# When the gathers of a tile may begin, in a two-layer graph network kernel

## The edit

The wait ahead of a tile's gathers asks for one maximum more: that of the tile just ahead. The two halves of `near` stay, and everything else stays as it was.

```diff
@@ -453,7 +453,7 @@
                 for t in range(T):
                     if t % 2 == 0:
                         pool.wait_ge(idx_ready, 2 * s + t // 2 + 1)
-                    pool.wait_ge(agg_made, T * s + t + 1)
+                    pool.wait_ge(agg_made, T * s + t + 2)
                     pool.nop(nofuse=True)
                     for k in range(S):
                         pool.indirect_dma_start(
```

## The program it belongs to

```python
# layer 0 (S = 25)
scores = jnp.where(mask, pri, neg_inf)          # pri = -arange(N)
vals, idx = jax.lax.top_k(scores, S)
feats = jax.vmap(lambda x, i: x[i])(X, idx)     # the gather
feats = jnp.where(valid[..., None], feats, neg_inf)
agg = feats.max(axis=2)
...
h = jnp.concatenate([X, agg], axis=-1)
out = jax.nn.relu(jnp.einsum('bnf,fo->bno', h, W) + b)
# layer 1
hidden = jnp.einsum('bni,oi->bno', x, W)
attn = attn1[:, :, None] + attn2[:, None, :]
attn = jax.nn.leaky_relu(attn, negative_slope=ALPHA)
attn = jnp.where(mask > 0, attn, attn + NEG_INF)
attn = jax.nn.softmax(attn, axis=-1)
out = jnp.einsum('bnm,bmo->bno', attn, hidden) + bias
# both
h = jnp.maximum(_layernorm(x, axis=-1), 0.0)
x = x + layer(h)
```

## Baseline

| what | value |
|---|---|
| median of 3 runs | 5798.64 us (5795.25 to 5812.1) |
| the profiled execution | 5818.29 us, its span 5816.4 us |
| mean granted TensorE clock | 0.665 |
| GpSimd busy | 3212.4 us (55%) |
| VectorE busy | 2958.0 us (51%) |
| TensorE busy | 2743.7 us (47%) |
| ScalarE busy | 1476.6 us (25%) |
| DMA | 809.25 MB, mean 139 GB/s |

### Profiler output for the unedited kernel

The page is one execution under the profiler, slowest core; times in us unless marked ns, Lnnn a source line. Parts: engine busy times, 40 slices in busy tenths (PEclk is TensorE's granted clock), DMA queues, the critical chain, the costliest instruction groups (busy, mean ns, idle before and its releaser), DMA issues.

```text
span 5816.4 us, 39139 instructions
## 1 busy us (share of the span) xinstructions
PE 2743.7 (47%) x10076; PEld 1744.3 (30%) x10076; DVE 2958.0 (51%) x6428; ACT 1476.6 (25%) x1490; POOL 3212.4 (55%) x3204
## 2 busy tenths in 40 slices
PE   2222254454444445444545445444544554444569
PEld 1111132232333333322323223232322333323346
DVE  5433454564446553555544556444655455555555
ACT  3111122232222222222322222222222222222124
POOL 5666655555655655565555555565555556565630
PEclk5555566666666666675667656666666666666689
DMA  6443434444434444344443344443444434443330
GB/s 253 144 144 124 148 127 132 158 153 135 139 115 151 163 151 132 112 147 160 148 132 128 129 156 152 133 143 114 153 160 151 133 115 144 150 154 129 125 102 26
DMA packets 228380, 809.25 MB, mean 139 GB/s; under 512 B 59461, under 2 KB 60362, under 8 KB 207818
## 3 DMA queue, kind: packets, MB, share of 16 engines
q0 software_dynamic: 153600, 419.64, 24.1%
q1 hardware_dynamic: 56298, 321.92, 15.1%
q10 hardware_dynamic: 18432, 67.12, 2.9%
HBM read 690.99 MB, written 119.54 MB: 139 GB/s over the span
## 4 chain that ended last, share of the span: by engine, by line
DVE 35%; another core or an unknown queue 24%; PE 18%; issue 16%; POOL 5%; ACT 2%; DVEq 1%; DMA 1%; ACTq 0%; POOLq 0%; SPq 0%
PE acc L1274 11%; DVE near L813 8%; DVE top L750 6%; DVE key L756 5%; POOL near L459 5%; DVE lin L835 3%; PE bank L1215 2%; DVE wgt L901 2%; DVE stat L698 1%; PE pen L1263 1%; PE pen L1260 1%; ACT wgt L544 1%; PE bank L1196 1%; DVE key L791 1%
## 5 line engine op out<-in xcount | busy, mean ns | idle before, releaser
L459 POOL DMA_INDIRECT near<-table_dram,idx x3200 | 3212.2, 1004 | 2388.9 <-DVE agg L816 1379.9
L1274 PE MATMUL acc<-hid,wgt 128*128 (+1 forms) x4096 | 1186.2, 444 | 208.2 <-issue 169.6
L901 DVE SCALAR_TENSOR_TENSOR wgt<-pen,a_slope,lin 128x512 f32<-128x512 f32 x512 | 367.9, 747 | 1767.5 <-remote 1517.5
L1274 PEld LDWEIGHTS acc<-hid,wgt 128*128 128x128 f32 x4096 | 891.7, 224 | 420.0 <-issue 270.7
L813 DVE TENSOR_TENSOR near<-near 128x3072 f32<-128x3072 f32 (+3 forms) x512 | 866.0, 1691 | 163.3 <-DMA near<-table_dram,idx 139.4
L539 ACT ACTIVATE lin<-a_b,a_rise 128x512 f32<-128x512 f32 x468 | 323.7, 719 | 1986.5 <-DVE wgt L901 1180.7
L1260 PE MATMUL pen<-m_r,ones_b 3*128 3x512 bf16 x468 | 228.0, 487 | 1088.1 <-DVE wgt L901 580.0
L1207 PE MATMUL bank<-cst,h_q 128*128 128x128 f32 x256 | 71.5, 373 | 1023.3 <-DVE agg L816 981.8
L750 DVE MAX8 top<-key 128x8 f32<-128x256 f32 x1024 | 392.1, 417 | 302.0 <-remote 190.0
L506 ACT ACTIVATE nm_t<-adj_i,big_c 128x2048 bf16<-128x2048 int32 x128 | 497.9, 3940 | 4.9 <-DMA adj_i<-in_adj_dram 4.9
L1215 PE MATMUL bank<-w_sb,h_t 128*128 128x256 f32 x1024 | 385.9, 542 | 104.6 <-ACT h_t L614 77.2
(11 more groups left out here) (143 smaller groups left out, 2132.8 us busy)
## 6 DMA issues: line engine op xcount, KB each, us to landing
adj_i<-in_adj_dram SPq DMA_DIRECT2D x128, 1024.0 KB
nmask_dram<-nm_t ACTq DMA_DIRECT2D x128, 512.0 KB
nm_q<-nmask_dram SPq DMA_DIRECT2D x29, 2048.0 KB
near<-table_dram,idx POOLq DMA_INDIRECT x3200
h_q<-table_dram SPq DMA_DIRECT2D x32, 512.0 KB
x_q<-in_x_dram SPq DMA_DIRECT2D x32, 512.0 KB
xmid_dram<-x_q SPq DMA_DIRECT2D x32, 512.0 KB
o_q<-xmid_dram SPq DMA_DIRECT2D x32, 512.0 KB
```

The lines of the kernel that those rows point to most:

```text
L459: pool.indirect_dma_start(out=near[:, t % 2, k, :], out_offset=None, in_=table, in_offset=bass.IndirectOffsetOnAxis(ap=idx[:, t, k:k + 1], ...
L901: nc.vector.scalar_tensor_tensor(wgt[:, c % 2, i * QR:(i + 1) * QR], pen[:, i, :], a2_slope[:, j:j + 1], lin[:, i, :], ALU.add, ALU.add).t ...
L1274: mm = nc.tensor.matmul(acc[:, t, 0:C + 1], wgt[:, c % 2, i * QR + t * P:i * QR + (t + 1) * P], hid[:, bass.ds(batch * NJ + j, 1), 0:C + 1 ...
```

## A guess before measuring

Nothing saturated; one tile of gathers in flight keeps maxima at least 44 us apart. 5799 + 285 (middle steps) + 140 (first four steps) = 6224 us, taken as 6200 because the tail may overlap some; range 5990 to 6360 us.

## On the chip

The kernel now needs 4.8% more time.

The changed kernel takes 6074.45 us (median of 8 runs, 6059.16 to 6086.89) against 5798.06 us before (also of 8): a ratio of 1.0476, 95% interval 1.0457 to 1.0494, so it is slower, by some 276 us. Its profiled execution has a span of 6078.3 us against 5816.4 us, 261.9 us more.

The account below looks back on a forecast made before the run.

Parts of the forecast that it names:

- The main cause: First interval of a middle step: gathers start only after the maximum just ahead, so it grows from 20.7 to about 45 us.
- What bounds it: Middle step: no engine saturated; the others stand still while gathers run, until some 5 us after the last gather's issue.
- The give-back in the second interval: Second interval of a middle step: gathers end 32 us after the maximum instead of 45, so 60.2 becomes about 46 us.
- Third and fourth interval: Middle step: both already contain one gather behind the maximum just taken, so they stay at 47 and 53 us.
- The step taken as the model: The middle step read from the trace: maxima 20.7, 60.2, 47.0 and 53.1 us apart, 181 us in all.
- the floor of an interval: Least time between two maxima: 31.3 us of issue, about 5 us of landing, 7.3 us of maximum, 44 us.
- the landing: Time until gathered data can be used: about 5 us, read from an early step, 262.03 to 298.98.
- The middle steps: 27 steps: each 191 to 192 us against 181, about 10.5 us more, about 285 us in all.
- The early steps: First four steps, without attention: three intervals grow to about 44 us, the long one gives back some 18; 140 us in all.
- The strongest way to the other side: Stalls in second and fourth interval vanish: step 176 us, kernel about 5750 us; chance of faster by over 0.3%: 0.06.

## Review

### Why the prediction was right, and where it was off

The prediction was slower, 6200 us in a range of 5990 to 6360; 6074 us were measured. The sign and the mechanism hold in the main; the loss was forecast nearly half as large again as it came (402 us for 276).

**The main cause.** With the wait on the tile just ahead, a maximum can't follow the one before it sooner than 25 gathers are issued, landed and folded: 40.9 us. Between the first two maxima of a step the kernel before needed 20.7 us, since tile 1's data lay ready. VectorE now waits 20.4 us for them there in each middle step; over the run its wait for gathered data rose from 139.4 to 879.8 us. Part comes back: the next interval fell from 60.3 to 46.3 us. The third grew by 1.1 us. Net 7.3 us a step for 27 steps, 197 of the 262 us that the profiled execution lost.

**What bounds it (said: other engines stand still while gathers run, until some 5 us after the last is issued).** Held for the length of the intervals, and shown by moving gathers; "stand still" is too strong. In the kernel before, VectorE idles 11.57, 11.15 and 10.70 us in the second interval, and only the last of these idle times ends after the gathers (at 2947.27, the last gather at 2941.76); at 2923.91 and 2935.82 one instruction each gets through. So the others are slowed, not stopped:

```profile
2923.91 0.75 DVE L901 SCALAR_TENSOR_TENSOR wgt<-pen,a_slope,lin 128x512 f32<-128x512 f32 x1 [11.57 <-remote]
2935.82 0.75 DVE L901 SCALAR_TENSOR_TENSOR wgt<-pen,a_slope,lin 128x512 f32<-128x512 f32 x1 [11.15 <-remote]
2947.27 1.41 DVE L901 SCALAR_TENSOR_TENSOR wgt<-pen,a_slope,lin 128x512 f32<-128x512 f32 x2 [10.70 <-remote]
```

The interval follows the end of the gathers. In one step each of four kernels (only tile 3 held back; the changed kernel; the kernel before; only tile 1 held back) the last gather is issued 15.2, 32.7, 46.5 and 57.5 us after maximum 1, and maximum 2 starts 27.6, 46.4, 60.2 and 76.2 us after it. With only tile 3's gathers held back until maximum 2, the second interval fell to 27.5 us and the third grew to 80.4, and the kernel took 5853.32 us against 5825.89, 0.55% more. With only tile 1's held back until maximum 0, three tiles were gathered in one stretch, the fourth interval had none and fell to 33.5 us from 49.8, and the kernel took 6394.89 us against 5825.89: tighter in one place, it is worse than tighter in all four, because the second interval then holds two tiles of gathers on top of the loss in the first. The whole change gets its 14 us back only because tile 3's wait takes that tile out of the second interval.

**The give-back in the second interval (said: 60.2 becomes about 46).** Measured 46.3. The gathers now end 14.0 us ahead of maximum 2's end, before 14.2 us: same tail, earlier end.

**Third and fourth interval (said: unchanged, 47 and 53).** The third 46.4 to 47.5, the fourth 49.8 to 49.7. The fourth is unchanged. The third grew by 1.1 us, some 30 us over 27 steps, which the forecast had at nothing; no run shows why. The step taken as the model, of 181 us, was slower than the mean of 177.2 us.

**The step that failed: the floor of an interval, sized at 44 to 45 us.** Measured 40.9: 0.8 us from the end of one maximum to the first gather, 31.0 us of issue, 1.8 us until the data are used, 7.3 us of maximum. The forecast had about 5 us for the landing in place of 1.8. It took them from tile 2 of an early step of the kernel before, whose gathers begin at 262.03 and whose data are used at 298.98: with 25 gathers of 1.25 us, issue was taken to end at 293.3. The rows of GpSimd there, and one of VectorE for the maximum of the tile before, show another division:

```profile
262.03 0.95 POOL L459 DMA_INDIRECT near<-table_dram,idx  x1 [21.20 <-DVE agg L816]
...
269.56 3.42 POOL L459 DMA_INDIRECT near<-table_dram,idx  x1 [0.31 <-issue]
273.28 1.49 POOL L459 DMA_INDIRECT near<-table_dram,idx  x1 [0.30 <-issue]
275.07 1.41 POOL L459 DMA_INDIRECT near<-table_dram,idx  x1 [0.30 <-issue]
...
296.21 0.95 POOL L459 DMA_INDIRECT near<-table_dram,idx  x1 [0.30 <-issue]
```

```profile
268.80 6.87 DVE L813 TENSOR_TENSOR near<-near 128x3072 f32<-128x3072 f32 x4
```

The last gather ends at 297.16, so the landing was 1.8 us there too. It was the issue that was long, 35.1 us, and most of the excess lies in three gathers that ran while VectorE folded another tile. That belongs to two tiles in flight: in the kernel before, 168 gathers ran wholly or in part during a maximum and took 1.74 us on average, the other 3032 took 0.96 us. In the changed kernel none of the 3200 runs during a maximum, and GpSimd's time in them fell from 3212.2 to 3076.4 us. The forecast thus charged the changed kernel with a cost that only the kernel before had. In the first interval that made some 4 us too much in each middle step, 27 x 4 = 110 us, against which stand the 30 us of the third interval; and about as much too much in three intervals of each early step. The middle steps were put at 10.5 us each and cost 7.3.

**The early steps (said: 35 us each, 140 us).** Measured 14.5 us each, 58 us. The three short intervals went to 41 us, not 44; two of them had been longer on average (19.5 and 31.4 us) than in the step read (14.9 and 30.2); and the fourth gave back 23.0 us, not 18. The last quad, for which the forecast had no term, added 9.7 us.

**The strongest way to the other side (stalls vanish, about 5750 us).** It didn't come: the fourth interval kept its time. In these runs an interval was rid of its stalls only when its gathers were gone or had ended some 15 us into it, and the change leaves one whole tile's in each.

### What to carry to other kernels

Where one engine's gathers slow the others, the order of the waits decides which stretch of their work stands still: judge a wait by what it puts into each interval of the step, not by whether it is stricter. A second buffer is worth what it hides in the shortest interval between two uses (here 20.2 us), less what two tiles in a row cost in the next (14.0 us). And take a landing time from the row of the last gather itself: 25 times the usual distance was 3.8 us less than the issue really took.

### What the runs showed of the hardware

While GpSimd issues indirect gathers, one each 1.25 us, VectorE and TensorE have idle stretches of 10 to 41 us. Single instructions get through between them, and the last stretch ends 3 to 8 us after the last gather is issued. In the fourth interval of a step the idle times are shorter, some 2 to 3 us, and many; with no gathers in it the same work takes 33.5 us instead of 49.8. Neither depends on the bytes: with the gathers' bytes cut from 419.64 to 105.06 MB, and as many gathers, the kernel took 5827.46 us against 5825.89. Yet five more gathers a step, with GpSimd idle for 20 us right behind them, cost 157 us.

The other way round, VectorE's maxima slow GpSimd: in the kernel before a gather takes 0.96 us on average, and 1.74 us while VectorE folds a tile's rows (the first of them 3.42 us in the rows above). What holds it up was not tried.

How the gathers hold the others up was not tried, nor whether it is GpSimd's issuing or what the DMA queue does with each gather. The trace puts many of these gaps down to "issue", that is to no semaphore: TensorE has one of 12.39 us at 2924.72 in the kernel before, and from 2942.10 on several single matmuls that start 0.7 to 1.4 us apart. That would fit instructions that come late. The Trainium skill, "Runtime: NRT & Kernel Launch", section "Instruction fetch mechanics", says that each engine's sequencer fetches its instructions through a DMA queue of its own. The trace neither confirms nor refutes that this is where they stand: its queues of the kind instruction hold 21 and 29 packets for the whole run. It stays open.

The Trainium skill, "Perfetto Trace Analysis", section "DMA Instruction — SWDGE (GPSIMD)", says that such an instruction's end in the profile is the end of descriptor generation and not of the transfer. The trace agrees: the last gather's row ends at 2863.33, and VectorE gets the data at 2865.15.
